# Order of score and value passes at the first query tile and between two sequences, in a pre-norm transformer layer on eight cores

**Profiler page.** How to read it: one execution, slowest core, us unless ns; L and a number is a source line. 1 busy time by engine, 2 the same in 40 slices (tenths; PEclk the granted TensorE clock), 3 DMA queues, 4 the chain that set the end, 5 groups by cost and what they waited for, 6 DMA issues and landing times.

```text
span 4160.0 us, 63546 instructions; the slowest of 8 cores (4129.4 to 4160.0 us)
## 1 busy us (share of the span) xinstructions
PE 4089.8 (98%) x24652; PEld 2428.1 (58%) x24652; DVE 1624.6 (39%) x2157; ACT 872.7 (21%) x1284; POOL 1066.6 (26%) x904
## 2 busy tenths in 40 slices
PE   8999999999999997999999999999999999999999
PEld 3444444444444443344444585868777786868585
DVE  4333333311121111112122365656655565746463
ACT  3111111110111000000111232323333232324241
POOL 0000000003444342320000052534434251515152
PEclk9999999999999998799999999999999999999999
DMA  5123233453344344511111354656555555656463
GB/s 161 42 81 107 86 112 112 126 174 83 98 101 114 86 124 141 156 52 42 31 46 41 107 175 145 214 157 194 167 184 176 176 175 174 187 164 196 157 191 119
DMA packets 290234, 538.42 MB, mean 129 GB/s; under 512 B 90131, under 2 KB 122899, under 8 KB 287636
## 3 DMA queue, kind: packets, MB, share of 16 engines
q1 hardware_dynamic: 225556, 398.54, 31.7%
q0 software_dynamic: 17280, 68.69, 6.0%
q10 hardware_dynamic: 47104, 67.12, 4.7%
HBM read 436.22 MB, written 116.92 MB: 133 GB/s over the span
## 4 chain that ended last, share of the span: by engine, by line
PE 96%; DMA 2%; DVE 0%; ACT 0%; issue 0%; SPq 0%; DVEq 0%; ACTq 0%; POOLq 0%
PE ps L1316 28%; PE ps L1206 16%; PE ps L1242 16%; PE ps L1341 14%; PE ps L1185 8%; PE ps L1172 8%; PE ps L1086 3%; PE ps L1226 1%; DMA k_hi<-k_scr 1%; PE ps L1113 1%; DMA v_hi<-v_scr 1%; PE ps L1258 1%; PE ps L1102 1%; PE ps L1069 0%; DMA wgu<-wgu_scr 0%
## 5 line engine op out<-in xcount | busy, mean ns | idle before, releaser
L1316 PE MATMUL ps<-xf_hi,wgu 128*128 128x256 bf16 x5376 | 1174.2, 273 | 3.9 <-DMA wgu<-wgu_scr 2.0
L1316 PE MATMUL ps<-xf_lo,wgu 128*128 128x256 f16 x5376 | 1174.2, 273 | 0.0
L989 DVE TENSOR_TENSOR cb<-cb,ps 128x512 f32<-128x512 f32 x768 | 493.1, 682 | 303.6 <-PE ps L1316 303.5
L1316 PEld LDWEIGHTS ps<-xf_hi,wgu 128*128 128x128 bf16 x5376 | 526.0, 98 | 66.5 <-issue 4.6
L1316 PEld LDWEIGHTS ps<-xf_lo,wgu 128*128 128x128 bf16 x5376 | 526.0, 98 | 61.3
L1341 PE MATMUL ps<-wdb,hf_hi 128*128 128x512 bf16 x1344 | 509.4, 379 | 0.0
L1341 PE MATMUL ps<-wdb,hf_lo 128*128 128x512 bf16 x1344 | 509.4, 379 | 0.0
L1206 PE MATMUL ps<-k_hi,qt 128*128 128x512 bf16 x2048 | 465.4, 387 | 17.6 <-DMA k_hi<-k_scr 15.9
L538 POOL TENSOR_TENSOR hsum<-h 128x256 f32<-128x256 f32 x288 | 201.2, 725 | 889.0 <-DVE h L999 889.0
L1206 PEld LDWEIGHTS ps<-k_hi,qt 128*128 128x128 bf16 x2048 | 203.5, 99 | 256.1 <-issue 49.7
L999 DVE SCALAR_TENSOR_TENSOR h<-cb,sg 128x512 f32<-128x512 f32 x192 | 319.9, 1666 | 83.5 <-ACT sg L731 83.5
(11 more groups left out here) (151 smaller groups left out, 4097.4 us busy)
## 6 DMA issues: line engine op xcount, KB each, us to landing
wgu<-wgu_scr SPq DMA_DIRECT2D x672, 256.0 KB, 2.9
wdb<-wd_scr SPq DMA_DIRECT2D x168, 512.0 KB, 3.7
wbuf<-wffn POOLq DMA_DIRECT2D x18, 1024.0 KB, 14.6
xsA<-x SPq DMA_DIRECT2D x32, 512.0 KB, 3.9
qt<-q_scr SPq DMA_DIRECT2D x32, 512.0 KB, 18.7
xres<-x SPq DMA_DIRECT2D x32, 512.0 KB, 5.5
x_scr<-x1t POOLq DMA_DIRECT2D x32, 512.0 KB, 7.6
x1s<-x_scr SPq DMA_DIRECT2D x32, 512.0 KB, 4.6
```

Of the source, the lines that this page charges most:

```text
L989: e.tensor_tensor(cb[:, cs], cb[:, cs], BANKS[bank % NBANK], op).then_inc(gu_v, 1)
L1316: ins = e.matmul(BANKS[b % NBANK][:, m * TH:(m + 1) * TH], wgu[slot][:, m * 512 + c * 128:m * 512 + (c + 1) * 128], x[:, x0:x0 + TH], star ...
```

**Starting point.**

| | value |
|---|---|
| three timed runs | 4164.88, 4377.05, 4541.43 us |
| the profiled execution | 4161.86 us, its slowest core's span 4160.0 us |
| TensorE (PE) busy on that core | 4089.8 us, 98% |
| VectorE, ScalarE, GpSimd busy | 1624.6, 872.7, 1066.6 us |
| chain that ended last | PE 96%, DMA 2% |
| slowest core (core 1) | 4160.0 us at a mean granted clock of 0.986 |
| fastest core (core 7) | 4129.4 us at a mean granted clock of 0.994 |
| waits of the whole run for keys and for values | 15.9 us and 9.0 us, once each |

**Reference program.**

```python
# x: (16, 2048, 1024) f32, one layer, one head of width 1024
def attn(x):                       # x is layernorm(x)
    q, k, v = split(x @ Wqkv + bqkv)
    s = einsum('bqd,bkd->bqk', q, k) / sqrt(1024)
    s = s * decay_mask             # gamma**(i-j) within a 128 x 128 diagonal block,
                                   # 0 above its diagonal, 1 outside of the block
    return softmax(s) @ v @ Wproj + bproj
x = x + attn(layernorm(x))
h = silu(layernorm(x) @ Wg.T) * (layernorm(x) @ Wu.T)   # hidden 3072
x = x + h @ Wd.T
```

**Modification.** The first tile's score passes move into the last projection block, around its first two value slots, and its softmax goes with them. In every tile but the first the pass with k_lo comes first. At tile 15 the transposes use two banks of ps0 beside the two of ps2, two value passes come before tile 16's scores and one after, and the value passes wait for each quarter of at_hi and at_lo instead of all. In SyncE's queue k_lo of the second sequence is loaded one step earlier, k_hi goes ahead of the queries, and v_hi follows the second value pass.

```diff
+        def p_bank(g, r):
+            if g % NQT == NQT - 1 and r >= 2:
+                return ps0[:, (r - 2) * 512:(r - 1) * 512]
+            return ps2[:, (r % 2) * 512:(r % 2 + 1) * 512]
...
+                last = (g + 1) % NQT == 0 and g + 1 < NG
+                if last:
+                    e.wait_ge(sc_mm, g + 1)
+                    load_k(s + 1, 0)
                 if g + 2 < NG:
                     e.wait_ge(sc_mm, g + 1)
                     load_q(g + 2)
-                if (g + 1) % NQT == 0 and g + 1 < NG:
-                    e.wait_ge(sc_mm, g + 1)
-                    load_k(s + 1, 0)
+                if (g + 2) % NQT == 0 and g + 2 < NG:
+                    e.wait_ge(kl_mm, g + 2)
                     load_k(s + 1, 1)
+                if last:
+                    e.wait_ge(vh_mm, g + 1)
+                    load_v(s + 1, 0)
+                    e.wait_ge(av_mm, g + 1)
+                    load_v(s + 1, 1)
                 if g + 2 < NG:
                     e.wait_ge(x1_ok, g + 1)
                     load_xres(g + 2)
-                if (g + 1) % NQT == 0 and g + 1 < NG:
-                    e.wait_ge(av_mm, g + 1)
-                    load_v(s + 1, 0)
-                    load_v(s + 1, 1)
...
+                        if st == NST - 1 and sl == DC + 3:
+                            exp(0)
...
-                    if g == 0 and r == 0:
-                        e.wait_ge(q_out, 32 * NST)
-                        e.wait_ge(v_out[0], 32 * NST * NSUB // 2)
-                        e.wait_ge(v_out[1], 32 * NST * NSUB // 2)
-                    e.copy(at_hi[:, r * 512:(r + 1) * 512], ps2[:, half(r % 2)]
+                    e.copy(at_hi[:, r * 512:(r + 1) * 512], p_bank(g, r)
                            ).then_inc(pth_ok, 1)
...
+                    if st == NST - 1 and sl == DC + 2:
+                        e.wait_ge(cq_ok, NG)
+                        e.tensor_scalar(cq[:, :], cq[:, :], ub2[:, 2 * DC:2 * DC + 1], None,
+                                        OP.add).then_inc(cq_ok, 1)
+                        softmax(0)
...
+            def scores(g, p):
+                s = g // NQT
+                order = ((0, k_hi), (1, k_hi), (0, k_lo)) if g == 0 else (
+                    (0, k_lo), (0, k_hi), (1, k_hi))
+                q, k = order[p]
+                if p == 0:
+                    e.wait_ge(q_in[g % 2], 16 * (g // 2 + 1))
+                    if g == 0:
+                        e.wait_ge(prl_ok, (NST - 1) * NSLOT + DC)
+                    else:
+                        e.wait_ge(exp_ok, g)
+                    if g > 0 and g % NQT == 0:
+                        e.wait_ge(ptl_ok, 4 * g)
...
+                if p == 0:
+                    ins.then_inc(kl_mm, 1)
+                if p == 2:
+                    ins.then_inc(sc_mm, 1)
...
+                    if st == NST - 1 and sl == DC:
+                        scores(0, 0)
+                        scores(0, 1)
+                    if st == NST - 1 and sl == DC + 2:
+                        scores(0, 2)
...
                 if n >= 2:
-                    e.wait_ge(ptl_ok, n - 1)
+                    e.wait_ge(ptl_ok, 4 * g if g % NQT == NQT - 1 else n - 1)
...
                     e.wait_ge(vh_in, 16 * (s + 1))
-                    e.wait_ge(ptl_ok, 4 * (g + 1))
...
+                    if kt % 4 == 0 and p == 0:
+                        e.wait_ge(pth_ok, 4 * g + kt // 4 + 1)
+                    if kt % 4 == 0 and p == 1:
+                        e.wait_ge(ptl_ok, 4 * g + kt // 4 + 1)
...
+                if p == 1:
+                    ins.then_inc(vh_mm, 1)
...
-            for p in range(3):
-                scores(0, p)
...
                 for p in range(3):
+                    if p == 2 and not more and g + 1 < NG:
+                        for q in range(3):
+                            scores(g + 1, q)
                     values(g, p)
...
-                if not more and g + 1 < NG:
-                    for p in range(3):
-                        scores(g + 1, p)
 
             def wait_bank(b):
                 if b < 4:
-                    e.wait_ge(exp_ok, NG)
+                    e.wait_ge(ptl_ok, 4 * NG)
```

More of the change, by code:

```diff
@@ L187, in build_program @@
         av_mm, x1_ok = sem("av_mm"), sem("x1_ok")
+        kl_mm, vh_mm = sem("kl_mm"), sem("vh_mm")
         x1_out = [sem("x1_out0"), sem("x1_out1")]
@@ L612, in store_block, with exp @@
                                 in_=srcs[l]).then_inc(done, 16)
+            def exp(g):
+                e.wait_ge(soft_v, 4 * (g + 1))
+                if g == 0:
+                    e.wait_ge(q_out, 32 * NST)
+                else:
+                    e.wait_ge(pt_tr, 4 * g)
+                    e.wait_ge(inv_ok, g)
+                e.activation(a32[:, 0:S], ps0[:, 0:S], AF.Exp, bias=mx_b[:, 1:2],
+                             scale=isqd, accum_out=ell[:, 0:1]).then_inc(exp_ok, 1)
             for st in range(NST):
@@ L644, in _ @@
                 store_v(st, NSUB - 1)
-            def exp(g):
-                e.wait_ge(soft_v, 4 * (g + 1))
-                if g == 0:
-                    e.wait_ge(q_out, 32 * NST)
[L650 to L654, removed]
             def evict_x(t):
@@ L675, in split_x @@
                     e.copy(xfh_c[:, k0:k1, :, js], x_view(k0, k1)).then_inc(xh_ok, 1)
-            exp(0)
             for g in range(NG):
@@ L848, in _ @@
                         norm(0, d - 1)
[L850 to L873, removed]
             def softmax(g):
@@ L899, in inv_sum @@
                 e.reciprocal(invl[:, g % 2:g % 2 + 1], ell[:, 0:1]).then_inc(inv_ok, 1)
+            for st in range(NST):
+                for sl in range(NSLOT):
+                    m = NSLOT * st + sl
+                    if st == NST - 1 and sl == DC + 2:
[3 more added lines that the diff above has]
+                        softmax(0)
+                    e.wait_ge(prh_ok, m + 1)
+                    if sl < DC:
+                        cs = slice(sl * TA, (sl + 1) * TA)
+                        e.scalar_tensor_tensor(qf_lo[:, cs], slot_bank(sl), ub[:, sl:sl + 1],
+                                               qf_hi[:, cs], OP.add, OP.subtract
+                                               ).then_inc(prl_ok, 1)
+                    else:
+                        j, h = (sl - DC) // NH, (sl - DC) % NH
+                        vs = slice((j % 2) * D + h * 512, (j % 2) * D + (h + 1) * 512)
+                        e.tensor_tensor(vt_lo[:, vs], slot_bank(sl), vt_hi[:, vs],
+                                        OP.subtract).then_inc(prl_ok, 1)
+                    if st + 1 < NST:
+                        if sl == 0:
+                            stats(st + 1)
+                        if sl in NORM_AT:
+                            norm(st + 1, NORM_AT[sl])
+                        if sl in LO_AT:
+                            split_xn(st + 1, LO_AT[sl])
+            inv_sum(0)
             def residual(g):
@@ L957, in x_lo @@
                                     xfh_c[:, k0:k1, :, js], OP.subtract).then_inc(xl_ok, 1)
-            softmax(0)
-            inv_sum(0)
             for g in range(NG):
@@ L965, in _ @@
                     e.wait_ge(pth_ok, 4 * g + r + 1)
-                    e.tensor_tensor(at_lo[:, r * 512:(r + 1) * 512], ps2[:, half(r % 2)],
+                    e.tensor_tensor(at_lo[:, r * 512:(r + 1) * 512], p_bank(g, r),
                                     at_hi[:, r * 512:(r + 1) * 512], OP.subtract
@@ L1153, in _ @@
                     tr_xn(0, d - 2)
+            def scores(g, p):
[5 more added lines that the diff above has]
+                    e.wait_ge(q_in[g % 2], 16 * (g // 2 + 1))
+                    if g == 0:
+                        e.wait_ge(prl_ok, (NST - 1) * NSLOT + DC)
+                    else:
+                        e.wait_ge(exp_ok, g)
+                    if g > 0 and g % NQT == 0:
+                        e.wait_ge(ptl_ok, 4 * g)
+                if k is k_hi:
+                    e.wait_ge(kh_in, 16 * (s + 1))
+                else:
+                    e.wait_ge(kl_in, 16 * (s + 1))
+                for dc in range(DC):
+                    for kb in range(NKB):
+                        ins = e.matmul(ps0[:, half(kb)],
+                                       qt[g % 2][:, q * D + dc * 128:q * D + (dc + 1) * 128],
+                                       k[:, dc * S + kb * 512:dc * S + (kb + 1) * 512],
+                                       start=(p == 0 and dc == 0),
+                                       stop=(p == 2 and dc == DC - 1))
+                if p == 0:
+                    ins.then_inc(kl_mm, 1)
+                if p == 2:
+                    ins.then_inc(sc_mm, 1)
             for st in range(NST):
@@ L1190, in _ @@
                         tr_xn(st + 1, TR_AT[sl])
[L1192 to L1212, removed]
             def tr_p(g, r):
@@ L1225, in tr_p @@
                     kt = r * 4 + i
```

(2 more changed lines are left out.)

**Effect.** Faster: a run takes 1.4% less time than it did.

The changed kernel takes 4099.77 us (median of 8 runs, 4099.02 at the lowest), a ratio of 0.9855 to the kernel before, 95% interval 0.9837 to 0.9872. Some executions of both kernels have a whole die at a lower clock for hundreds of microseconds more; they are left out of every ratio, which is why the plain median of before, 4370.08 us, is no base to compare with. The compared executions of before have a median of 4161.7 us. The profiled execution after took 4100.04 us, and its cores' spans are 4091.7 to 4098.2 us, all at a mean granted clock of 0.997.

What follows compares the result with a forecast made beforehand. TensorE, busy 98% of the span, was taken to bound the kernel; 4160 us less 8 at the start, 28 at the boundary and 31 of clock gave 4093 us, with a range of 4068 to 4126.

Steps and rivals of the forecast that it cites:

- the two places: Around the first query tile and at the change of sequence, the only places where attention's matmuls were said not to run back-to-back.
- The first tile gives 8 us: At the start: the 6.19 us wait for the first exponential goes, with about 2 us of low clock behind it.
- the value loads keep some 24 us against the 17.1 they need: At the start: the value loads keep some 24 us with scores moved between projection slots, against 17.1 before.
- The high keys land 18 to 25 us after issue and leave a wait of 0 to 4 us: At the sequence change: some 21 us of matmuls between issue and first use cut the 15.95 us wait to 0 to 4.
- The sum: On the profiled core: 4160 less 8 at the start, 28 at the boundary and 31 of clock, giving 4093 us.
- a load of the same 4 MB that took 17.8 us: Basis for the high keys' forecast: a 4 MB load with less beside it, against their 37.0 us before.
- The softmax stop goes from 6.17 to about 0: At the second sequence's first exponential: the last value pass covers the softmax, so the 6.17 us wait goes to about 0.
- the one for the high values from 9.00 to 0: At the second sequence's high values: sent off a pass after the high keys, some 50 us before use, ending the 9.00 us wait.
- 28 us at the boundary: At the sequence change: waits of 31.1 us less 3 left.
- 31 us of clock: After the boundary waits: granted clock 0.81 through at least 100 us, costing some 19 us there and about 30 in all.
- its way to no gain: High keys still take 37 us, TensorE idles 15 us, the clock falls for longer, first value load late: about 4168 us.
- the core at 4129.4 us: Cross-check: a core that kept its clock, 4129 us, less 36 gives the same forecast as the profiled core.

**Why the prediction was right or wrong.**

The main cause first. The time went from 4161.7 to 4099.5 us, 62 us, in two parts. 37 us are shorter stops of TensorE with the lower clock right behind them, seen on every core (4131.5 to 4094.4 us in the mean, on cores without a longer loss of clock): about 9 at the first tile, since that part alone gave 9.1 us, and about 28 at the boundary between the sequences. There the place of the loads in the queue is what counts: with the old load order under the new passes the kernel lost 39 us again. The other 25 us are the clock: in the kernel before, some pair of cores in each execution ran a stretch of 160 to 170 us at a granted clock of 0.81 or lost more, which makes a core 29 us longer in the mean (4160.2 against 4131.5 us); in the changed kernel none of 24 pairs did. What took the stretch away is the pass order, which covers the softmax of the second sequence's first tile: with the old order put back alone, two of four executions had the stretch and none of six with the new one; with the high keys also sent off earlier, it was three of four against none of three.

Point by point:

- **TensorE bounds the kernel and only its stops at the two places matter.** Right. Its busy share rose from 98 to 99%.
- **The first tile gives 8 us, and the value loads keep some 24 us against the 17.1 they need.** The gain was right, 9.1 us when changed alone. The room was not: the high values had 18 us from issue to use (48 us in the kernel before) and took 15.7 to 18.4 us, so that two of the eight cores waited, 0.58 and 0.35 us. That it was no more was luck.
- **The high keys land 18 to 25 us after issue and leave a wait of 0 to 4 us.** This is the step that failed. They took 32.1 us and TensorE waited 11.65 us (7.2 to 12.4 by core). The sum took off 31.1 us of stops less 3 left, where 10 were left in the mean of the cores. The estimate came from a load of the same 4 MB that took 17.8 us at the end of the projection, beside ScalarE's stores and before GpSimd's traffic began. Here the DMA engines were 92% busy at 265 GB/s over the whole flight, and GpSimd's queue moved 3.41 MB in it, 39% of their time; taking the low keys out from beside the high ones had saved only 5 us (36.3 to 31.1 us in the mean of the cores). The load of the high values, issued at 1592 us, while the keys were in flight, is not the reason: with the value loads put back to their old place the high keys still took 29.3 to 32.8 us. How much GpSimd's traffic alone costs no run shows. The Trainium skill, page "DMA: Bandwidth & Descriptors", section "Issuing engines are not separate DMA queues", says that transfers issued by different engines share the same 16 DMA engines and interleave; this agrees with the shares of the two queues, 53% and 39% of the same engines' time. And the prediction took the time of issue as given, though the high keys were free 25 us earlier: issued then, with nothing else changed, the stop was gone and the kernel took 4085.9 us.
- **The softmax stop goes from 6.17 to about 0, the one for the high values from 9.00 to 0.** Right, both: neither is left at the boundary on any of the eight cores. With the value loads alone put back, the second came back as 13.0 to 13.9 us.
- **28 us at the boundary.** Measured 28.0 us (37.1 less 9.1), but that was luck, as errors cancel: the keys' stop was some 7 us longer than assumed, while the stops of before were 33.3 us and not 31.1 on the cores without the stretch, and the sum had left out the small stops of tile 15 (3.1 us, then 2.2) and the lower clock right behind each stop of the kernel before. On its core 7, which had no stretch at 0.81, the passes after the stops took 16.05, 9.09 and 8.58 us where the full clock gives 13.98, 7.07 and 7.07.
- **31 us of clock.** The size was about right (29 us by core, 25 us in the time of the slowest), the cause was not. The prediction put the stretch behind the stops in general, and its way to no gain was a 15 us stop that brings the low clock back. Stops of 34.1 and 15.6 us, with the old load order, brought none on 16 pairs; the old pass order with its single stop of 6.2 us for the softmax, and no other at the boundary longer than 2.4 us, brought it on 6 of 16. Over all kernels, the four with that order and stop had the stretch on 51 of 120 pairs (25 of 30 executions) and the four without on none of 68 (17 executions).
- **The predicted time, 4093 us.** Measured 4099.8 us, within the range. The difference is mostly that the slowest of eight cores is some 5 us above their mean (4099.5 against 4094.4), and that the core at 4129.4 us, from which 36 us were taken off, was itself 2 us under the mean of its kind (4131.5).

What stays open: why the old order with its stop of 6.2 us brings the stretch and longer stops for data do not, and whether the stop or the order is the trigger. The stops differ in more than length: the one for the softmax is 6.17 us on each of the eight cores, while those for data differ by core (7.2 to 12.4 us after the change), so that the cores may restart apart from each other. Whether that is what counts was not tried. Nor can the stop for the softmax be the only trigger: on cores 4 and 5 of the profiled execution of before, the stretch began ahead of it, behind two stops of 1.2 and 1.9 us between the transposes and the value passes of tile 15, and ended some 160 us later (core 4):

```profile
1583.39 1.22 PE L1226 MATMUL ps<-ident,a 128*128 128x128 f32 x8 [1.18 <-DVE at_lo L966]
1586.48 7.07 PE L1242 MATMUL ps<-v_hi,at_hi 128*128 128x512 bf16 x32 [1.86 <-DVE at_lo L966]
1593.38 8.51 PE L1242 MATMUL ps<-v_hi,at_lo 128*128 128x512 bf16 x32
...
1746.54 8.36 PE L1242 MATMUL ps<-v_hi,at_hi 128*128 128x512 bf16 x32
1754.74 7.07 PE L1242 MATMUL ps<-v_hi,at_lo 128*128 128x512 bf16 x32
```

The change replaced these two by one of 2.2 us, and no kernel with that one and without the stop for the softmax had a stretch.

**What to carry to other kernels.**

Ask of each load in an in-order queue not only what it waits for itself but what stands ahead of it: here the keys stood 25 us, and in the kernel before the high values 50 us, behind the wait of a small load that TensorE did not need. Size a load by one that ran beside the same traffic, not by the quickest of the same size: 17.8 us became 32.1 us. And when the time is that of the slowest of many cores, sort all cores' spans into groups before explaining the slowest: here 25 of 62 us belonged to a clock stretch that half the pairs did not have.

**What the hardware showed that was not expected.**

A granted clock of 0.81 of 2.4 GHz, neither of TensorE's two levels, held for 160 to 170 us under dense matmuls (32 of them in 8.57 instead of 7.07 us), on both cores of a pair and not on the other pair of the die, and then went back to full with the load unchanged. The Trainium skill, page "TensorE: Matmul & The Clock Gate", section "Seeing it yourself", knows this level: a peak-current limit that takes a whole die to 13/16 of the clock and holds while the load lasts. The level agrees with the 0.81 of the windows; the extent does not, as pairs went alone (cores 0 and 1 at 4122.8 and 4124.1 us, cores 2 and 3 of the same die at 4092.7 and 4095.4 us in one execution) and it ended by itself, and here the measurement decides. That the longest stops did not bring it was not expected either: 0 of 16 pairs after stops of 34 and 15.6 us, 6 of 16 under the old pass order with one of 6.2 us.
